# The first microseconds of a pairwise-interaction kernel: ids first on one DMA queue, one-hots begun with their ids alone, a second PSUM bank for two sets of fields, and seven products ahead of the data

## The chip, the core and the metric

The kernel runs on one core of a Trainium2 chip. The metric is the device time of one execution in microseconds, the median of several. The engines named are TensorE (PE, with PEld for its weight loads), VectorE (DVE), ScalarE (ACT), GpSimd (POOL) and SyncE (SP, which here only issues transfers). Transfers are issued by SP, ACT and POOL, each on a queue of its own (q1, q10 and q0 in the profile), and run on 16 DMA engines.

## What is computed

512 samples have 32 ids each. Every id picks a row of 64 numbers from its field's table. For each of the 496 pairs of fields, one row goes through a 64 x 64 matrix of the pair and is multiplied with the other, and the sum is one feature. A small network makes one number of 496 features and 16 dense inputs:

```python
e = jnp.stack([tbl_0[ids[:, 0]], tbl_1[ids[:, 1]], ...], axis=1)
p = emb_inputs[:, ROW]
q = emb_inputs[:, COL]
kp = jnp.einsum('bpj,ipj->bpi', p, kernel)
outputs = jnp.sum(kp * q, axis=-1)
h = jnp.concatenate([z, dense_ctx], axis=1)
h = jnp.maximum(h @ W_top1 + b_top1, 0.0)
h = jnp.maximum(h @ W_top2 + b_top2, 0.0)
y = h @ W_top3
```

## The kernel before

The 32 fields are taken in 16 stages of two. Stage l makes `e_pair[:, l]`, the two fields' rows turned so that the 64 numbers of each lie on partitions and the 512 samples along the free dimension. The stage's products follow ("forms" on PE into one of three PSUM slots, a multiplication on DVE into `prod`, and, eight tiles at a time, "sums" on PE into the bank `z_ps`). `steps()` writes the order of all this out by hand: `("fields", l)` stands before the last three products of stage l - 1 (FIELDS_AHEAD = 3), so PE comes to the fields of stage 5 while stage 4 is still being worked on. PE takes its instructions in that order and stops at the first whose data isn't there.

Fields are fetched in two ways.

- **Gathered** (stages 2 and 4 to 15): POOL issues eight indirect DMAs per stage (L322), four for each field, which pick the rows by `ids_sb`. Stages 4 to 7 go to `kept`, the others to a ring `gathered`. POOL begins when `ids_in` tells that the ids are there (L310). PE turns what has landed (`turn`, L498 to L511) into the bank `f_ps`, and ACT copies the bank to `e_pair` (L368).
- **One-hot** (stages 0, 1 and 3, six fields with tables of 1000 rows): for each set s of two fields SP loads the ids, spread to all partitions (L276), and the two tables (L280), all five DMAs on one semaphore `small_in[s]`. DVE makes eight one-hot blocks (L414). The table is split into three bf16 parts, whose sum is the f32 value: ACT copies the table to PSUM (`copy_table`, L341), DVE subtracts the upper part (L420), ACT copies the rest (`copy_rest`, L337), DVE subtracts again (L423). PE multiplies each part by the eight blocks (L492), 48 matmuls per set, into `f_ps`. One set waits for the copy of the set before out of that bank (L479).

The ids for the gathers are loaded by ACT (L329), and `row_no`, the numbers that the one-hots are compared with, behind them on the same queue (L330). After the three sets SP issues 13 loads of pair matrices (`k_sb`) and `k_diag`, then waits for the last one-hot set before it loads the network's weights into the same memory (L294 to L299).

Of the kernel before, what the change touches and what calls it, by code (L numbers as in the profile page):

```python
# [9 lines left out]
ALU = mybir.AluOpType  # L10
ACT = mybir.ActivationFunctionType

P = 128
FIELDS = 32
D = 64
# [14 lines left out]

PARTS = 3
ONE_HOT_BUFS = 2

H1, H2 = 512, 256
KC1, KC2, NC1, NC2 = 4, H1 // P, H1 // P, H2 // P
# [105 lines left out]
def build(nc, dense, ids, small_ids, row_numbers, tables, k_diag_pairs, k_pairs, w1, w2, b1, b2_w3, out):  # L141
# [28 lines left out]
    with ExitStack() as ctx:  # L170
# [3 lines left out]
        def sem(name):  # L174
            return ctx.enter_context(nc.semaphore(name))
# [42 lines left out]

        ids_in = sem("ids_in")
        row_no_in = sem("row_no_in")  # L220
        small_in = [sem(f"small_in{s}") for s in range(n_small)]
        gather_in = [sem(f"gather_in{i}") for i in range(GATHER_BUFS)]
        kept_in = [sem(f"kept_in{i}") for i in range(len(WIDE_K))]
# [30 lines left out]
        def upper(words):  # L254

            return words.bitcast(BF16)[:, 1::2]

        def slot_of(i):
            return slots[product_no[i] % PSUM_BUFS]

# [11 lines left out]

        @block.sync
        def _(sp):
            def load_small(s):
                sp.dma_start(ids_all[:, s, :], small_ids[s:s + 1, :].broadcast_to([P, 2 * B])).then_inc(small_in[s], 16)  # L276
                for f in (0, 1):
                    rows = tables[SMALL_FIELDS[2 * s + f]].rearrange("(p c) d -> p (c d)", c=SMALL_C)
                    for part in (slice(0, SMALL_EVEN), slice(SMALL_EVEN, SMALL_P)):
                        sp.dma_start(small[part, s, f * B:(f + 1) * B], rows[part, :]).then_inc(small_in[s], 16)  # L280

            def load_k(g):
                a, e = K_GROUPS[g]
                sp.dma_start(k_sb[:, a:e, :].rearrange("p n m -> p (n m)"),
                             k_pairs[:, a * P:e * P]).then_inc(k_in[g], 16)

            for s in range(n_small):
                load_small(s)
            load_k(0)
            sp.dma_start(k_diag[:].rearrange("p n m -> p (n m)"), k_diag_pairs).then_inc(k_diag_in, 16)  # L290
            for g in range(1, len(K_GROUPS)):
                load_k(g)

            sp.wait_ge(one_hots_used, n_small)  # L294
            sp.dma_start(w1_sb, w1.rearrange("(c p) n -> p c n", p=P)).then_inc(weights_in, 16)
            sp.dma_start(w2_sb, w2.rearrange("(c p) n -> p c n", p=P)).then_inc(weights_in, 16)
            sp.dma_start(b1_sb[:], b1).then_inc(weights_in, 16)
            sp.dma_start(early[:, rows_at:rows_at + 2 * H2], b2_w3.broadcast_to([P, 2 * H2])).then_inc(weights_in, 16)
            sp.dma_start(z_rows[:, :, WIDE_PAIRS:], dense.rearrange("p (t n) -> p t n", t=BT)).then_inc(dense_in, 16)  # L299
            sp.wait_ge(y_made, BT)  # L300
            sp.dma_start(out.rearrange("(p t) o -> p (t o)", t=BT), y_sb[:]).then_inc(y_out, 16)
            sp.wait_ge(y_out, 16)
# [23 lines left out]

        @block.scalar
        def _(act):
            act.dma_start(ids_sb[:].rearrange("p t f -> p (t f)"), ids).then_inc(ids_in, 16)  # L329
            act.dma_start(row_no[0:SMALL_P, :], row_numbers).then_inc(row_no_in, 16)  # L330
            groups_left = list(range(KC1 - 1))

            def copy_rest(s):
# [3 lines left out]
                nc.scalar.copy(rest[0:SMALL_P, s % ONE_HOT_BUFS, :], slots[s][0:SMALL_P, :]).then_inc(rest_copied, 1)  # L337

            def copy_table(s):
                act.wait_ge(small_in[s], 5 * 16)  # L340
                nc.scalar.copy(slots[s][0:SMALL_P, :], small[0:SMALL_P, s, :]).then_inc(table_copied, 1)  # L341

            for s in range(ONE_HOT_BUFS):
# [17 lines left out]
            for i in range(len(order) + LAG):  # L361
                if i < len(order) and order[i][0] == "fields":
                    l = order[i][1]
                    if l in one_hot_no:
                        act.wait_ge(one_hots_used, one_hot_no[l] + 1)
                    else:
                        act.wait_ge(fields_turned, gather_no[l] + 1)
                    nc.scalar.copy(e_pair[:, l, :], f_ps[:]).then_inc(e_made, 1)  # L368
                    act.wait_ge(e_made, l + 1)
                    if l >= 4:  # L370
                        act.wait_ge(mults_made, mults_by[order.index(("diagonal", l // 4 * 4 - 1))])
                    at, of, to = diagonal(l % 4)
                    factor = slice((1 - of) * D, (2 - of) * D)
                    nc.scalar.copy(e_diag[to * D:(to + 1) * D, at, :], e_pair[factor, l, :]).then_inc(e_diag_made, 1)  # L374
                    if ONE_HOT_BUFS - 1 + l in range(ONE_HOT_BUFS, n_small):
                        copy_rest(ONE_HOT_BUFS - 1 + l)
                if i - WIDE_LAG in wide_no:
                    row_sums(i - WIDE_LAG)
                if i == len(order):
                    act.wait_ge(z_rows_turned, 1)  # L380
                    nc.scalar.copy(z_sb[:, KC1 - 1, :], f_ps[:]).then_inc(z_rows_copied, 1)
                for g in groups_after.get(i, []):
                    if g + 1 == chunk_ends[groups_left[0]]:
                        kc = groups_left.pop(0)
                        act.wait_ge(sums_made, g + 1)
                        if kc == 0:
                            act.wait_ge(one_hots_used, n_small)
                        nc.scalar.copy(z_sb[:, kc, :], z_ps[:]).then_inc(z_copied, 1)
# [6 lines left out]
        def _(dve):  # L395
# [3 lines left out]
            nc.vector.memset(flat[0:D, 0:16 * 32:34], 1.0).then_inc(select_made, 1)  # L399
            nc.vector.memset(flat[D:P, 1:16 * 32:34], 1.0).then_inc(select_made, 1)  # L400

            def one_hots(s):
                dve.wait_ge(small_in[s], 5 * 16)
                if s == 0:
                    dve.wait_ge(row_no_in, 16)
                if s >= ONE_HOT_BUFS:
                    dve.wait_ge(one_hots_used, s - ONE_HOT_BUFS + 1)
                m = s % ONE_HOT_BUFS

                words = slots[s][0:SMALL_P, :]  # L410

                def some(cs):
                    for c in cs:
                        nc.vector.tensor_scalar(one_hot[m][0:SMALL_P, c, :], ids_all[0:SMALL_P, s, :],  # L414
                                                row_no[0:SMALL_P, c:c + 1], None,
                                                ALU.is_equal).then_inc(one_hots_made, 1)

                some(range(SMALL_C // 2))
                dve.wait_ge(table_copied, s + 1)
                nc.vector.tensor_tensor(words, words, upper(small[0:SMALL_P, s, :]), ALU.subtract).then_inc(rest_made, 1)  # L420
                some(range(SMALL_C // 2, SMALL_C))
                dve.wait_ge(rest_copied, s + 1)
                nc.vector.tensor_tensor(low[0:SMALL_P, m, :], words, upper(rest[0:SMALL_P, m, :]),  # L423
                                        ALU.subtract).then_inc(low_made, 1)

            def product(i):
# [23 lines left out]
                else:  # L450
# [2 lines left out]
                    nc.vector.tensor_tensor(to, ps[:], e_diag[:].rearrange("p n b -> p (n b)"),  # L453
                                            ALU.mult).then_inc(mults_made, 1)

            for s in range(n_small):
                one_hots(s)
            for i in products:
                product(i)
            dve.wait_ge(weights_in, 4 * 16)  # L460
# [13 lines left out]
        def _(pe):  # L474
            def one_hot_products(l):
                s = one_hot_no[l]
                pe.wait_ge(small_in[s], 5 * 16)
                if l > 0:
                    pe.wait_ge(e_made, l)  # L479
                m = s % ONE_HOT_BUFS  # L480
                parts = (upper(small[0:SMALL_P, s, :]), upper(rest[0:SMALL_P, m, :]), low[0:SMALL_P, m, :])
                for n, part in enumerate(parts):
                    if n == 1:
                        pe.wait_ge(rest_copied, s + 1)
                    if n == 2:
                        pe.wait_ge(low_made, s + 1)
                    for c in range(SMALL_C):
                        if n == 0:
                            pe.wait_ge(one_hots_made, SMALL_C * s + c + 1)
                        for f in (0, 1):  # L490
                            at = f * B + c * D
                            last = nc.tensor.matmul(f_ps[f * D:(f + 1) * D, :], part[:, at:at + D],  # L492
                                                    one_hot[m][0:SMALL_P, c, f * B:(f + 1) * B],
                                                    start=(n == 0 and c == 0),
                                                    stop=(n == PARTS - 1 and c == SMALL_C - 1))
                last.then_inc(one_hots_used, 1)

            def turn(l):  # L498
# [3 lines left out]
                else:  # L502
                    r = ring_no[l]
                    of = gathered[:, r % GATHER_BUFS, :, :, :]
                    pe.wait_ge(gather_in[r % GATHER_BUFS], 2 * BT * 16 * (r // GATHER_BUFS + 1))
                if l > 0:
                    pe.wait_ge(e_made, l)
                for t in range(BT):
                    rows = of[:, t, :, :].rearrange("p f d -> p (f d)")
                    last = nc.tensor.transpose(f_ps[:, t * P:(t + 1) * P], rows, ident[:])  # L510
# [72 lines left out]

            pe.wait_ge(ident_made, 1)
            pe.wait_ge(select_made, 3)
            for i in range(len(order) + LAG):
                if i == len(order):
                    turn_rows()
# [60 lines left out]
```

## Time and profile before

| | |
|---|---|
| Time, median of 3 runs | 227.45 us (227.22 to 227.62) |
| Profiled execution, its own time | 227.15 us |
| Its span, first to last instruction | 225.3 us |
| PE busy | 211.7 us (94%) |
| DVE busy | 165.1 us (73%) |
| ACT busy | 137.9 us (61%) |
| POOL busy | 100.3 us (45%) |
| DMA: q1 (SP) | 12.32 MB |
| DMA: q0 (POOL) | 3.41 MB |

Busy shares are means over the whole span. The change is made in the first 42 us, so its stretch is read by the timeline of each engine there, and the chain of waits tells which engine or transfer held the end at which time.

### The profile page before, as it was taken

What the parts mean: (1) busy time and instruction counts of PE and PEld (TensorE: products, weight loads), DVE (VectorE), ACT (ScalarE), POOL (GpSimd) and SP (SyncE); (2) the same over time, 40 slices, a digit from 0 to 9 for tenths busy, and PEclk for the clock granted to TensorE, in tenths of its full rate; (3) what the DMA queues carried; (4) which work ended last, traced back from release to release, by engine and by line L of the source; (5) the groups of instructions that cost most, each with busy time, mean ns of one, the idle gap of its engine ahead of it and who ended that gap; (6) DMA issues with size and microseconds to landing.
All of it is one profiled execution on the core that took longest, in us unless ns stands there. A gap on an engine that the chain in (4) does not pass through costs nothing.

```text
span 225.3 us, 4115 instructions
## 1 busy us (share of the span) xinstructions
PE 211.7 (94%) x1272; PEld 91.4 (41%) x1272; DVE 165.1 (73%) x171; ACT 137.9 (61%) x941; POOL 100.3 (45%) x110
## 2 busy tenths in 40 slices
PE   0498899999999999999999999999999999999995
PEld 0145452334435443344334454344344443333473
DVE  1699319777798878978798887998799788940053
ACT  2333522220899996865765499999999869921110
POOL 1777777777777777777777772000000000000000
PEclk9999999999999999999999999999999999999999
DMA  5999999411111111111111110000000000000000
GB/s 168 246 322 389 399 389 360 103 29 25 31 27 29 26 31 25 27 30 27 28 25 31 26 29 15 3 0 0 4 0 0 4 0 0 3 0 0 0 1 0
DMA packets 8957, 16.06 MB, mean 71 GB/s; under 512 B 3066, under 2 KB 3706, under 8 KB 8936
## 3 DMA queue, kind: packets, MB, share of 16 engines
q1 hardware_dynamic: 5334, 12.32, 16.4%
q0 software_dynamic: 3328, 3.41, 7.1%
q8 instruction: 10, 0.16, 0.3%
q10 hardware_dynamic: 274, 0.07, 0.2%
q14 instruction: 11, 0.09, 0.1%
HBM read 15.80 MB, written 0.00 MB: 70 GB/s over the span
## 4 chain that ended last, share of the span: by engine, by line
PE 80%; POOL 10%; DMA 5%; issue 3%; DVE 0%; DVEq 0%
PE slot L523 36%; PE z_ps L554 19%; PE slot L532 11%; POOL kept L322 7%; PE slot L570 6%; POOL gathered L322 4%; PE slot L604 3%; PE f_ps L510 3%; DMA kept<-tbl,ids_sb 2%; DMA ids_sb<-ids 2%; PE slot L539 1%; PE f_ps L581 0%; DVE slot L468 0%; DVE early L470 0%; DVEq L170 0%
## 5 line engine op out<-in xcount | busy, mean ns | idle before, releaser
L447 DVE TENSOR_TENSOR prod<-slot,e_pair 128x1024 f32<-128x1024 f32 x92 | 108.5, 1218 | 26.6 <-PE slot L523 26.5
L357 ACT ACTIVATE prod<-prod 128x64 f32<-128x64 f32 x448 | 107.2, 242 | 23.4 <-DVE prod L442 23.3
L523 PE MATMUL slot<-e_pair,k_sb 64*128 64x512 f32 x368 | 93.2, 615 | 0.0
L357 ACT ACTIVATION_READ_ACCUMULATOR prod<-prod 128x1 f32 x448 | 84.1, 188 | 0.0
L322 POOL DMA_INDIRECT gathered<-tbl,ids_sb x72 | 68.7, 955 | 26.0 <-issue 21.6
L523 PEld LDWEIGHTS slot<-e_pair,k_sb 64*128 64x128 f32 x368 | 31.5, 185 | 44.9 <-DVE prod L447 20.9
L554 PE MATMUL z_ps<-prod,select 128*32 128x512 f32 x384 | 46.2, 598 | 0.0
L442 DVE TENSOR_TENSOR prod<-slot,kept 128x1024 f32<-128x1024 f32 x28 | 34.1, 1217 | 3.3 <-PE slot L532 3.3
L322 POOL DMA_INDIRECT kept<-tbl,ids_sb x32 | 30.8, 964 | 9.8 <-issue 9.8
L532 PE MATMUL slot<-k_sb,e_pair 64*128 64x256 f32 x224 | 29.7, 383 | 0.0
L532 PEld LDWEIGHTS slot<-k_sb,e_pair 64*128 64x128 f32 x224 | 21.0, 186 | 15.6 <-DVE prod L447 6.7
L368 ACT COPY e_pair<-f_ps 128x512 f32<-128x512 f32 x16 | 9.2, 578 | 25.4 <-PE f_ps L510 15.2
L492 PE MATMUL f_ps<-early 125*64 125x512 bf16 x96 | 14.5, 470 | 9.2 <-DVE early L414 8.9
L554 PEld LDWEIGHTS z_ps<-prod,select 128*32 128x32 f32 x384 | 10.0, 109 | 30.5 <-issue 27.6
L570 PE MATMUL slot<-early 128*128 128x512 f32 x32 | 14.2, 595 | 0.0
L492 PEld LDWEIGHTS f_ps<-early 125*64 125x64 bf16 x96 | 6.8, 128 | 16.8 <-issue 11.7
L463 DVE TENSOR_SCALAR early<-slot,b_sb 128x512 f32<-128x512 f32 x2 | 1.5, 752 | 14.4 <-PE slot L570 14.4
L374 ACT COPY e_diag<-e_pair 64x512 f32<-64x512 f32 x16 | 9.9, 617 | 2.3 <-DVE prod L453 1.8
L414 DVE TENSOR_SCALAR early<-early,row_no 125x1024 bf16<-125x1024 int16 x16 | 6.7, 481 | 5.8 <-DMA early<-tbl 5.8
L570 PEld LDWEIGHTS slot<-early 128*128 128x128 f32 x32 | 5.9, 190 | 7.5 <-issue 7.5
L604 PE MATMUL slot<-early 128*128 128x256 f32 x32 | 7.1, 379 | 0.0
L510 PE MATMUL f_ps<-ident,gathered 128*128 128x128 f32 x36 | 5.9, 286 | 0.8 <-ACT e_pair L368 0.8
(32 smaller groups left out, 61.0 us busy)
## 6 DMA issues: line engine op xcount, KB each, us to landing
early<-tbl SPq DMA_DIRECT2D x6, 240.0 KB
gathered<-tbl,ids_sb POOLq DMA_INDIRECT x72, 2.4
early<-w SPq DMA_DIRECT2D x1, 1024.0 KB
k_sb<-k_pairs SPq DMA_DIRECT2D x1, 960.0 KB
k_sb<-k_pairs SPq DMA_DIRECT2D x1, 896.0 KB, 21.8
k_sb<-k_pairs SPq DMA_DIRECT2D x1, 832.0 KB, 20.0
early<-small_ids SPq DMA_DIRECT2D x3, 256.0 KB
k_sb<-k_pairs SPq DMA_DIRECT2D x2, 384.0 KB, 9.1
```

Source lines behind the costliest of these rows:

```text
L322: nc.gpsimd.indirect_dma_start(to[:, t, f, :], None, tables[field], bass.IndirectOffsetOnAxis(ap=ids_sb[:, t, field:field + 1], axis=0),). ...
L357: last = nc.scalar.activation(rows[:, c, j, p, :], rows[:, c, j, p, :], ACT.Copy, accum_out=z_rows[:, 2 * q + j, at:at + 1])
L374: nc.scalar.copy(e_diag[to * D:(to + 1) * D, at, :], e_pair[factor, l, :]).then_inc(e_diag_made, 1)
L442: nc.vector.tensor_tensor(to.rearrange("p (c j n) -> p c j n", c=2, j=2), ps[:].rearrange("p (c j n) -> p c j n", c=2, j=2), other.broadca ...
L447: nc.vector.tensor_tensor(to.rearrange("p (f b) -> p f b", f=2), ps[:].rearrange("p (f b) -> p f b", f=2), other, ALU.mult).then_inc(mults ...
L492: last = nc.tensor.matmul(f_ps[f * D:(f + 1) * D, :], part[:, at:at + D], one_hot[m][0:SMALL_P, c, f * B:(f + 1) * B], start=(n == 0 and c ...
L510: last = nc.tensor.transpose(f_ps[:, t * P:(t + 1) * P], rows, ident[:])
L523: last = nc.tensor.matmul(ps[:, f * B:(f + 1) * B], k_sb[rows, n, :], e_pair[rows, l, :], start=True, stop=True)
L532: last = nc.tensor.matmul(ps[:, at:at + WIDE_COLS], e_pair[rows, l, t * P:(t + 1) * P], weights, start=True, stop=True)
L554: last = nc.tensor.matmul(z_ps[32 * strip:32 * strip + 32, :], select[:, u, :], prod[:, product_no[i] % PROD_BUFS, half * B:(half + 1) * B ...
L570: last = nc.tensor.matmul(h_ps(n), w1_sb[:, kc, n * P:(n + 1) * P], z_sb[:, kc, :], start=(kc == K_ORDER[0]), stop=(kc == K_ORDER[-1]), sk ...
L604: last = nc.tensor.matmul(h_ps(NC1 + t)[:, 0:H2], h1_sb[:, kc, t * P:(t + 1) * P], w2_sb[:, kc, :], start=(kc == 0), stop=(kc == KC2 - 1))
```

## The change

SP issues the ids of the gathers first. The ids of set 0 move to ACT's queue, behind `row_no`. Each set's ids get a semaphore of their own (`small_ids_in`), and the one-hots wait for that alone; ACT's table copy and PE wait for the four table DMAs. On DVE the eight one-hots of set 0 come in a row, and three of the next set's come between the two subtractions of a set. Stages 1 and 3 come into `z_ps`, which is free until the first sums; set 1 then waits for no copy, and set 2 for that of stage 1. Ahead of the loop PE makes seven products of constants in `z_ps`, whose result is overwritten.

```diff
+ONE_HOTS_BETWEEN = 3
+FIRST_PRODUCTS = 7
...
+        def bank_of(l):
+            return z_ps if l in ONE_HOT_STAGES[1:] else f_ps
...
+            def load_small_ids(s):
+                sp.dma_start(ids_all[:, s, :],
+                             small_ids[s:s + 1, :].broadcast_to([P, 2 * B])).then_inc(small_ids_in[s], 16)
...
-            for s in range(n_small):
+            sp.dma_start(ids_sb[:].rearrange("p t f -> p (t f)"), ids).then_inc(ids_in, 16)
+            load_small(0)
+            for s in range(1, n_small):
+                load_small_ids(s)
                 load_small(s)
...
-            act.dma_start(ids_sb[:].rearrange("p t f -> p (t f)"), ids).then_inc(ids_in, 16)
             act.dma_start(row_no[0:SMALL_P, :], row_numbers).then_inc(row_no_in, 16)
+            act.dma_start(ids_all[:, 0, :], small_ids[0:1, :].broadcast_to([P, 2 * B])).then_inc(small_ids_in[0], 16)
...
-                act.wait_ge(small_in[s], 5 * 16)
+                act.wait_ge(small_in[s], 4 * 16)
...
-                    nc.scalar.copy(e_pair[:, l, :], f_ps[:]).then_inc(e_made, 1)
+                    nc.scalar.copy(e_pair[:, l, :], bank_of(l)[:]).then_inc(e_made, 1)
...
+            one_hots(0, range(SMALL_C))
             for s in range(n_small):
-                one_hots(s)
+                rest_part(s)
+                if s + 1 < n_small:
+                    one_hots(s + 1, range(ONE_HOTS_BETWEEN))
+                low_part(s)
+                if s + 1 < n_small:
+                    one_hots(s + 1, range(ONE_HOTS_BETWEEN, SMALL_C))
...
-                pe.wait_ge(small_in[s], 5 * 16)
-                if l > 0:
-                    pe.wait_ge(e_made, l)
+                pe.wait_ge(small_in[s], 4 * 16)
+                if s > 1:
+                    pe.wait_ge(e_made, ONE_HOT_STAGES[s - 1] + 1)
...
-                if l > 0:
-                    pe.wait_ge(e_made, l)
+                pe.wait_ge(e_made, max(f + 1 for f in range(l) if bank_of(f) is f_ps))
...
+            for _ in range(FIRST_PRODUCTS):
+                nc.tensor.matmul(z_ps[:, 0:B // 2], ident[:], select[:].rearrange("p s m -> p (s m)")[:, 0:B // 2],
+                                 start=True, stop=True)
```

The two queues at the start of the program, before: SP's first three rows, then ACT's first four.

```order
L276 DMA early<-small_ids 128x1024
L280 DMA early<-tbl 120x512
L280 DMA early<-tbl 5x512
L329 DMA ids_sb<-ids 128x128
L330 DMA row_no<-row_numbers 125x8
L341 ACT_TABLE_LOAD
L341 COPY slot<-early 125x1024 [waits small_in0]
```

The same rows of the change.

```order
L298 DMA ids_sb<-ids 128x128
L291 DMA early<-tbl 120x512
L291 DMA early<-tbl 5x512
L343 DMA row_no<-row_numbers 125x8
L344 DMA early<-small_ids 128x1024
L355 ACT_TABLE_LOAD
L355 COPY slot<-early 125x1024 [waits small_in0]
```

The ids of the gathers and the spread ids of set 0 have changed queues; the ids are now SP's first transfer, the spread ids ACT's second.

DVE behind its three memsets, sets 0 and 1, before:

```order
L414 TENSOR_SCALAR early<-early,row_no 125x1024 [waits row_no_in,small_in0]
L414 TENSOR_SCALAR early<-early,row_no 125x1024 x3
L420 TENSOR_TENSOR slot<-slot,early 125x1024 [waits table_copied]
L414 TENSOR_SCALAR early<-early,row_no 125x1024 x4
L423 TENSOR_TENSOR early<-slot,early 125x1024 [waits rest_copied]
L414 TENSOR_SCALAR prod<-early,row_no 125x1024 [waits small_in1]
```

And in the change:

```order
L424 TENSOR_SCALAR early<-early,row_no 125x1024 [waits row_no_in,small_ids_in0]
L424 TENSOR_SCALAR early<-early,row_no 125x1024 x7
L431 TENSOR_TENSOR slot<-slot,early 125x1024 [waits table_copied]
L424 TENSOR_SCALAR prod<-early,row_no 125x1024 [waits small_ids_in1]
L424 TENSOR_SCALAR prod<-early,row_no 125x1024 x2
L436 TENSOR_TENSOR early<-slot,early 125x1024 [waits rest_copied]
```

The first subtraction stands behind eight one-hots where it stood behind four, and the one-hots between the two subtractions belong to the next set.

PE's first rows, before:

```order
L492 MATMUL f_ps<-early 64x512 x48
L492 MATMUL f_ps<-prod,early 64x512 x48
L510 MATMUL f_ps<-ident,gathered 128x128 x4
L523 MATMUL slot<-e_pair,k_sb 128x512 x2
L492 MATMUL f_ps<-early 64x512 x48
```

And in the change:

```order
L606 MATMUL z_ps<-select,ident 128x256 x7
L512 MATMUL f_ps<-early 64x512 x48
L512 MATMUL z_ps<-prod,early 64x512 x48
L529 MATMUL f_ps<-ident,gathered 128x128 x4
L542 MATMUL slot<-e_pair,k_sb 128x512 x2
L512 MATMUL z_ps<-early 64x512 x48
```

Seven products are new in front, and two of the three sets have another bank; from here to the end PE's order is the one of before.

## Rows read from the trace of the kernel before

**Rows 1.** Page: busy time of each engine.

```profile
PE 211.7 (94%) x1272; PEld 91.4 (41%) x1272; DVE 165.1 (73%) x171; ACT 137.9 (61%) x941; POOL 100.3 (45%) x110
```

**Rows 2.** Chain that ended last: start us, us, what (22 gathers between).

```profile
0.74 4.81 DMA ids_sb<-ids
...
5.82 1.10 POOL gathered L322
...
35.98 5.56 DMA kept<-tbl,ids_sb
41.59 0.66 PE f_ps L510 x4
```

**Rows 3.** Timeline of POOL: start us, us, engine, line, operation.

```profile
45.96 0.94 POOL L322 DMA_INDIRECT kept<-tbl,ids_sb  x1 [0.30 <-issue]
...
75.92 0.94 POOL L322 DMA_INDIRECT gathered<-tbl,ids_sb  x1 [0.30 <-issue]
```

**Rows 4.** Timeline of PE: the turns of stages 6 and 9.

```profile
48.73 0.66 PE L510 MATMUL f_ps<-ident,kept 128*128 128x128 f32 x4
...
78.59 0.66 PE L510 MATMUL f_ps<-ident,gathered 128*128 128x128 f32 x4
```

**Rows 5.** DMA issues, 24 to 26.5 us: median us to landing.

```profile
kept<-tbl,ids_sb POOLq DMA_INDIRECT x3, 5.6
```

**Rows 6.** All gathers into `kept`, then into `gathered`, from issue to landing.

```profile
DMA to landing us min/median/max: 2.2/3.1/6.6
DMA to landing us min/median/max: 2.3/2.4/3.3
```

**Rows 7.** DMA queues, 1 to 2.7 us: packets, MB, share of 16 engines.

```profile
q1 hardware_dynamic: 60, 0.12, 28.9%
q10 hardware_dynamic: 34, 0.02, 3.8%
```

**Rows 8.** DMA queues, 2.7 to 4.6 us.

```profile
q1 hardware_dynamic: 239, 0.43, 71.3%
q10 hardware_dynamic: 239, 0.05, 15.8%
```

**Rows 9.** DMA issues, 222 us to the end.

```profile
y<-y_sb SPq DMA_DIRECT2D x1, 2.0 KB, 1.4
```

**Rows 10.** Timeline of DVE.

```profile
7.49 1.71 DVE L414 TENSOR_SCALAR early<-early,row_no 125x1024 bf16<-125x1024 int16 x4 [5.80 <-DMA early<-tbl]
...
26.36 1.23 DVE L423 TENSOR_TENSOR early<-slot,early 125x1024 bf16<-125x1024 f32 x1 [3.59 <-ACT early L337]
```

**Rows 11.** Timeline of ACT.

```profile
10.38 1.01 ACT L337 COPY early<-slot 125x1024 f32<-125x1024 f32 x1 [1.87 <-DVE slot L420]
```

**Rows 12.** Timeline of PE to the turn of stage 5.

```profile
8.12 1.92 PE L492 MATMUL f_ps<-early 125*64 125x512 bf16 x8 [8.12 <-DVE early L414]
10.79 7.26 PE L492 MATMUL f_ps<-early 125*64 125x512 bf16 x40 [0.74 <-DVE early L414]
18.77 5.37 PE L492 MATMUL f_ps<-prod,early 125*64 125x512 bf16 x48 [0.73 <-issue]
24.91 0.63 PE L510 MATMUL f_ps<-ident,gathered 128*128 128x128 f32 x4 [0.77 <-ACT e_pair L368]
...
26.91 5.37 PE L492 MATMUL f_ps<-early 125*64 125x512 bf16 x48 [0.31 <-issue]
...
37.66 1.92 PE L554 MATMUL z_ps<-prod,select 128*32 128x512 f32 x16
...
39.51 1.99 PE L523 MATMUL slot<-e_pair,k_sb 64*128 64x512 f32 x8
```

**Rows 13.** Timeline of PEld, two matmuls to a row.

```profile
15.91 0.18 PEld L492 LDWEIGHTS f_ps<-early 125*64 125x64 bf16 x2 [0.25 <-issue]
16.34 1.23 PEld L492 LDWEIGHTS f_ps<-early 125*64 125x64 bf16 x12 [0.25 <-issue]
```

**Rows 14.** Span and granted clock.

```profile
core 0: 225.3 us, clock 0.998
```

**Rows 15.** Chain that ended last: 16 products of 256 columns in f32.

```profile
215.61 6.92 PE slot L604 x32
```

More of the change, by code:

```diff
@@ L220, in build @@
         row_no_in = sem("row_no_in")
+        small_ids_in = [sem(f"small_ids_in{s}") for s in range(n_small)]
         small_in = [sem(f"small_in{s}") for s in range(n_small)]
@@ L274, in _ @@
         def _(sp):
+            def load_small_ids(s):
+                sp.dma_start(ids_all[:, s, :],
+                             small_ids[s:s + 1, :].broadcast_to([P, 2 * B])).then_inc(small_ids_in[s], 16)
             def load_small(s):
-                sp.dma_start(ids_all[:, s, :], small_ids[s:s + 1, :].broadcast_to([P, 2 * B])).then_inc(small_in[s], 16)
                 for f in (0, 1):
@@ L400, in _, with one_hots @@
             nc.vector.memset(flat[D:P, 1:16 * 32:34], 1.0).then_inc(select_made, 1)
-            def one_hots(s):
-                dve.wait_ge(small_in[s], 5 * 16)
+            def one_hots(s, cs):
+                dve.wait_ge(small_ids_in[s], 16)
                 if s == 0:
@@ L407, in one_hots, with rest_part, low_part @@
                     dve.wait_ge(one_hots_used, s - ONE_HOT_BUFS + 1)
-                m = s % ONE_HOT_BUFS
-                words = slots[s][0:SMALL_P, :]
[L412 to L418, printed above, removed]
+                for c in cs:
+                    nc.vector.tensor_scalar(one_hot[s % ONE_HOT_BUFS][0:SMALL_P, c, :], ids_all[0:SMALL_P, s, :],
+                                            row_no[0:SMALL_P, c:c + 1], None,
+                                            ALU.is_equal).then_inc(one_hots_made, 1)
+            def rest_part(s):
+                words = slots[s][0:SMALL_P, :]
                 dve.wait_ge(table_copied, s + 1)
                 nc.vector.tensor_tensor(words, words, upper(small[0:SMALL_P, s, :]), ALU.subtract).then_inc(rest_made, 1)
-                some(range(SMALL_C // 2, SMALL_C))
+            def low_part(s):
+                m, words = s % ONE_HOT_BUFS, slots[s][0:SMALL_P, :]
                 dve.wait_ge(rest_copied, s + 1)
@@ L491, in one_hot_products @@
                             at = f * B + c * D
-                            last = nc.tensor.matmul(f_ps[f * D:(f + 1) * D, :], part[:, at:at + D],
+                            last = nc.tensor.matmul(bank_of(l)[f * D:(f + 1) * D, :], part[:, at:at + D],
                                                     one_hot[m][0:SMALL_P, c, f * B:(f + 1) * B],
```

## The prediction

> **What bounds the kernel now.** The page comes first: PE is busy 211.7 of 225.3 us [rows 1], so in most of the span only less PE work, or PE work that starts earlier, can help. The chain of waits says where the rest is. It begins with the ids, which land 4.81 us after their issue, goes through 24 gathers on POOL (stages 2, 4 and 5) without a gap other than issue time, then through the landing of the last of them, and reaches PE only at 41.59 us, at the turn of stage 5. From there to the end it is PE work without a stop [rows 2]. So one number decides, the time at which PE passes the turn of stage 5, and every later microsecond follows it. Two things must be there at that point: PE itself, and the gathered fields. In this execution they come together: the chain's landing is at 41.54, and PE finished what stands ahead at 41.50, 39.51 + 1.99 [rows 12]. What arrives earlier on one side alone gains nothing.
>
> Next the timeline of POOL, for how far the gathers of later stages are ahead of PE. The last gather of stage 6 starts at 45.96 and that of stage 9 at 75.92 [rows 3]; PE turns them at 48.73 and 78.59 [rows 4], 2.77 and 2.67 us later. A gather lands a median 2.4 us after its issue once the loads are over [rows 6]. So stages 6 to 9 have 0.3 to 0.5 us to spare, and POOL needs 10 us for a stage (eight times 0.94 and 0.30). PE can't run ahead of POOL in this stretch: what it gains is what POOL gains plus at most these 0.3 us.
>
> **The change, part by part.**
>
> *Ids first on SP's queue.* This is the term that counts. POOL's first gather starts at 5.82, 0.28 us after the ids land at 5.54 [rows 2]. In the first microseconds ids and spread ids share the engines: by 2.7 us SP's queue has moved 60 packets and ACT's 34 [rows 7], and in the next 1.9 us both moved 239 [rows 8]. 274 packets are all that ACT's queue has, so its last left at about 4.6, and a landing came some 0.9 us later. Now the ids' 128 packets (one row of 512 B for each partition) are at the head of a queue that moved its first packet at about 1.5 us. At that queue's pace at the start, 60 packets in 1.2 us of 2 KB each, they take 2.6 us and land at 1.5 + 2.6 + 0.9 = 5.0, an earlier start of only 0.5 us. At the pace of ACT's queue later, 239 in 1.9 us, they take 1.0 and land at 3.4, 2.1 us earlier. No landing can be expected under the 1.4 us of the 2 KB output [rows 9], which would be 2.1 us, 3.4 earlier. The busy shares say that a 2 KB packet holds an engine 131 ns (28.9% of 16 engines for 1.7 us, over 60) and a 512 B one 30 ns, so I take a value near the fast end: landing at 3.85, **1.7 us earlier**. What runs against it in the meantime is `row_no` and then the spread ids on ACT's queue.
>
> The 24 gathers are the same, at the same pace, so the last of stage 5 starts at 35.98 - 1.7 = 34.3. Its landing took 5.56 us, since SP's loads are still running [rows 2]; gathers of 24 to 26 us took a median 5.6 [rows 5], the worst of all 6.6 [rows 6]. With 5.6 the fields land at 39.9, **1.7 us before 41.59**; with 6.6, only 0.7. The loads neither grow nor shrink, and the weights behind them are issued earlier but queue behind the same matrices, so I leave the landing time at 5.6.
>
> *What PE does before that.* The one-hots of set 0 now wait for spread ids alone. These are ACT's second issue, at about 1.3 us; they land no later than the 7.49 at which DVE began [rows 10], and no sooner than 1.3 + 1.4. I take 5.6, since 256 KB go out beside SP's tables, as they did before. DVE then has 24 one-hots of 0.42 us (four in 1.71) and six subtractions of 1.23 [rows 10]. Set by set: the eight one-hots end at 9.0, the first subtraction at 10.2, ACT's copy of 1.01 us [rows 11] at 11.3, the second subtraction at 12.7 (three one-hots of set 1 between), and the last subtraction of all ends at 24.2 where it ended at 27.59 [rows 10]. PE's three sets cost 5.37 us each at its faster pace [rows 12]: set 0 ends at 14.9 (before 18.05), set 1, with no wait for a bank, at 20.7 (24.14), set 2 at 27.9 (32.28). **PE would stand at the turn of stage 5 some 4.4 us earlier**, at 37.1, and wait 2.8 us for the gathers. So this part, as large as it is, is worth nothing beyond the 1.7 us; it only has to be at least 1.7.
>
> *Seven products ahead of the data.* In set 0 pairs of matmuls follow every 0.43 us, until 16.34 (one such step, from 15.91, is shown); then twelve weight loads fit in 1.23 [rows 13], and the next set's 24 pairs take 5.37, 0.22 each [rows 12]. 512 columns in 0.43 us is TensorE's level of 1.2 GHz, 0.22 that of 2.4, though the granted clock reads 0.998 for the whole run [rows 14]. Before the rise PE had worked since 8.12 with one pause of 0.74 us [rows 12]. The new products, 256 columns in f32, cost 0.43 us each at the higher level (16 in 6.92, [rows 15]), so 0.87 at the lower: at most 6.1 us from 1.8 on, over by 7.9, where PE waits for tables until about 7.5 anyway. Cost: 0 to 0.4 us of the 4.4. Gain, if they bring the rise: already in the 4.4. If they don't, set 0 pays 3.5 us more and PE's lead is 1.9; with the spread ids also as late as 7.49 the lead is gone. I give that pair of misses 4 in 100.
>
> *The bank and the wait counts.* `z_ps` is unused until the first sums at 37.66, after all three sets [rows 12]; no price. Stage 2's turn moves from 24.91 [rows 12] to about 20.7. The 24 gathers come every 1.31 us on average (30.16 over 23 steps), so its eighth starts at 4.1 + 9.2 = 13.3 and lands by 19.9 even at 6.6 us; no wait there.
>
> **Sum.** 1.7 us off the profiled execution's 227.15 is 225.45. That execution is 0.30 below the median of 227.45, so the forecast is **225.8 us**.
>
> **Rivals.**
>
> *The ids land no earlier.* Both queues feed the same engines, and in [rows 8] they moved packet for packet; if the ids stay interleaved with as much as before, the landing gains under 0.4 us and the time is 227.1 to 227.45. The Trainium skill, "DMA: Bandwidth & Descriptors", section "Issuing engines are not separate DMA queues", says that queues of different engines interleave on the same 16 DMA engines, and by that rule alone the exchange of queues saves issue time only. The trace agrees on the interleaving, but it also shows packets of ids and of spread ids alternating from 1.8 us on, and the spread ids are now issued 0.6 us later than the ids. Here also the case in which stage 5's landing takes 6.6 us and eats a small gain. Chance 0.09.
>
> *PE's whole lead counts.* If stage 5 landed by 37.1, the gain would be 4.4 and the time 223.05. That needs POOL 4.4 us earlier, more than an ids landing of 1.4 us allows. A part of it, 2.1 to 3.0 us of gain, is open. Chance for more than 2.6: 0.06.
>
> *Slower: the new wait costs PE its clock.* PE would now idle 2.8 us at the turn of stage 5. In the trace its longest pause after 16.34 is the 0.77 us before stage 2's turn [rows 12], and it kept the higher level through it; nothing longer is shown. If the level falls there, the climb back is priced by the first one: half pace from 8.12 to 16.34, 8.2 us, half of it lost, 4.1. The time would be 227.45 - 1.7 + 4.1 = 229.85. It decides from the point where the pause is long enough for a fall, and the larger PE's lead, the longer the pause. The Trainium skill, "TensorE: Matmul & The Clock Gate", section "HAM oscillation — how this bites in real kernels", tells of a kernel whose waits for DMA sent the array back to its slow level each time; no run here shows such a fall yet. Chance 0.06.
>
> **How the numbers follow.** Forecast (gathers decide, gain 0.5 to 2.6): 0.79; more than that 0.06; no earlier ids 0.09; slower 0.06. About 0.2%, 0.45 us, is what a measurement can tell from no change here. Faster is the first two, 0.85; same 0.09; slower 0.06. The range goes from a gain of 2.6 (ids at 3.2 us and the 0.3 us of stages 6 to 9) to one of 0.5 (slow ids, or 1.7 less a landing of 6.6): 224.8 to 226.95. It leaves out most of the last three cases.
>
> **What would show it.** POOL's first gather near 4.1 us (3.7 to 5.3); the last of stage 5 near 34.3. A wait of PE at the turn of stage 5 for the DMA into `kept`, of 1 to 4 us, where there was none. Set 2 ending near 28, with pairs at 0.22 us in set 0. From that turn on, the same chain of PE work, 182 us long. It would be wrong if the first gather moved and the turn of stage 5 did not, if PE waited for something else there, or if the pairs behind the wait ran at 0.43 us.

## The result and the profile after

The changed kernel takes 224.64 us (median of 4 runs, 224.47 to 224.73), the kernel before 227.33 us beside it (4 runs, 227.16 to 227.62). The ratio is 0.9878, with a 95% interval of 0.9865 to 0.989: faster by 1.2%, 2.7 us. The forecast was 225.8, its range ended at 224.8. The profiled execution took 224.67 us, 2.48 less than that of before.

The chain of waits of the changed kernel, in order of time (start us, us, what), at its head and where it passes from POOL to PE:

```profile
0.74 2.04 DMA ids_sb<-ids
2.78 0.28 issue
3.05 1.10 POOL gathered L336
...
33.67 5.43 DMA kept<-tbl,ids_sb
39.10 0.04 issue
39.14 0.66 PE f_ps L529 x4
39.80 1.92 PE slot L542 x8
```

It is the chain of [rows 2], earlier. The ids take 2.04 us instead of 4.81, the first gather starts at 3.05 instead of 5.82 (2.77 earlier), the last of stage 5 at 33.67 instead of 35.98 (2.31), it lands after 5.43 instead of 5.56, and PE turns stage 5 at 39.14 instead of 41.59, **2.45 us earlier**. The span is 222.9 instead of 225.3, 2.4 less, so all behind that turn only moved.

The timeline of PE in the changed kernel (start us, us, engine, line, operation, the pause before it and what ended it):

```profile
1.84 5.89 PE L606 MATMUL z_ps<-select,ident 128*128 128x256 f32 x14 [1.84 <-DVE select L414]
7.66 2.52 PE L512 MATMUL f_ps<-early 125*64 125x512 bf16 x16
11.96 3.65 PE L512 MATMUL f_ps<-early 125*64 125x512 bf16 x32 [1.78 <-ACT early L351]
15.44 5.68 PE L512 MATMUL z_ps<-prod,early 125*64 125x512 bf16 x48
22.90 5.37 PE L512 MATMUL z_ps<-early 125*64 125x512 bf16 x48
35.50 1.99 PE L542 MATMUL slot<-e_pair,k_sb 64*128 64x512 f32 x8
39.14 0.66 PE L529 MATMUL f_ps<-ident,kept 128*128 128x128 f32 x4 [1.66 <-DMA kept<-tbl,ids_sb]
```

Against [rows 12]: set 0's last 16 pairs take 3.65 us, 0.23 a pair, set 1 begins without a wait for a bank, set 2 ends at 28.27 instead of 32.28. PE is at the turn of stage 5 at 37.49 instead of 41.50, 4.0 us earlier, and there it waits 1.66 us for the gathers, where it waited less than 0.1 us before.

The timeline of DVE, the ends of its early work, against [rows 10]:

```profile
6.46 3.26 DVE L424 TENSOR_SCALAR early<-early,row_no 125x1024 bf16<-125x1024 int16 x8 [4.77 <-DMA early<-small_ids]
9.63 1.23 DVE L431 TENSOR_TENSOR slot<-slot,early 125x1024 f32<-125x1024 f32 x1
...
23.33 1.23 DVE L436 TENSOR_TENSOR early<-slot,early 125x1024 bf16<-125x1024 f32 x1 [1.45 <-ACT early L351]
```

The one-hots begin at 6.46 instead of 7.49, 1.0 us earlier, and the last subtraction ends at 24.56 instead of 27.59.

### The profile page after: what moved, and what is told of

The parts are those of the page before. It is cut to its first block, busy times and chain, and to the rows that moved or that the text cites. A ratio compares the mean times of both kernels' runs of the same rounds, so it can differ in the third digit from the quotient of the medians.

```text
span 222.9 us, 4144 instructions
## 1 busy us (share of the span) xinstructions
PE 214.5 (96%) x1286; PEld 93.6 (42%) x1286; DVE 165.2 (74%) x171; ACT 137.8 (62%) x941; POOL 100.9 (45%) x110
## 4 chain that ended last, share of the span: by engine, by line
PE 81%; POOL 11%; DMA 3%; issue 3%; DVE 0%; DVEq 0%
PE slot L542 37%; PE z_ps L573 19%; PE slot L551 12%; POOL kept L336 7%; PE slot L589 6%; POOL gathered L336 4%; PE slot L626 3%; PE f_ps L529 3%; DMA kept<-tbl,ids_sb 2%; PE slot L558 1%; DMA ids_sb<-ids 1%; PE f_ps L600 0%; DVE slot L488 0%; DVE early L490 0%; DVEq L173 0%
## 5 line engine op out<-in xcount | busy, mean ns | idle before, releaser
L336 POOL DMA_INDIRECT gathered<-tbl,ids_sb x72 | 69.1, 960 | 23.2 <-issue 21.6
L382 ACT COPY e_pair<-f_ps 128x512 f32<-128x512 f32 x14 | 8.1, 579 | 16.9 <-PE f_ps L529 16.8
L512 PE MATMUL f_ps<-early 125*64 125x512 bf16 x48 | 6.2, 385 | 1.8 <-ACT early L351 1.8
L606 PE MATMUL z_ps<-select,ident 128*128 128x256 f32 x14 | 5.9, 610 | 1.8 <-DVE select L414 1.8
L351 ACT COPY early<-slot 125x1024 f32<-125x1024 f32 x3 | 3.0, 1009 | 6.2 <-DVE slot L431 6.2
```

What stands on the lines that cost most here:

```text
L336: nc.gpsimd.indirect_dma_start(to[:, t, f, :], None, tables[field], bass.IndirectOffsetOnAxis(ap=ids_sb[:, t, field:field + 1], axis=0),). ...
L382: nc.scalar.copy(e_pair[:, l, :], bank_of(l)[:]).then_inc(e_made, 1)
```

## The experiments

Every kernel was run beside the kernel before on the same chip; its median there was 227.41, 227.26 and 227.24 us in the three batches (runs 1 to 4, 5 to 8, 9 to 12). The batches ran on different chips, so kernels of different batches are compared best by their ratios to the kernel before. The theory under test: **two things meet at the turn of stage 5, PE's early work and the gathers' landing, and the later one sets the end.** The rivals: the ids alone made the gain, or PE's earlier sets alone.

### 1. The ids first, alone (in the kernel before)

```diff
-            act.dma_start(ids_sb[:].rearrange("p t f -> p (t f)"), ids).then_inc(ids_in, 16)
...
+            sp.dma_start(ids_sb[:].rearrange("p t f -> p (t f)"), ids).then_inc(ids_in, 16)
             for s in range(n_small):
                 load_small(s)
```

> The kernel before with one edit: the ids of the gathers are SP's first transfer, nothing else moved. Theory (two things meet at the turn of stage 5, and the later decides): POOL's first gather starts near 3.0 us, the last of stage 5 near 33.5 and lands near 39, but PE still comes to that turn at 41.5 or up to 0.4 later, since set 0's tables stand behind 64 KB more; no wait for the gathers, and the time is 227.0 to 227.7, no gain. Rival (the ids alone made the gain): 224.5 to 225.0.

Measured: 226.65 us (226.0 to 226.96), ratio 0.9955 (0.9939 to 0.997). The timelines of POOL, then PE:

```profile
2.84 1.10 POOL L323 DMA_INDIRECT gathered<-tbl,ids_sb  x1 [1.38 <-DMA ids_sb<-ids]
...
33.53 0.94 POOL L323 DMA_INDIRECT kept<-tbl,ids_sb  x1 [0.31 <-issue]
```

```profile
39.52 1.99 PE L523 MATMUL slot<-e_pair,k_sb 64*128 64x512 f32 x8
41.44 0.66 PE L510 MATMUL f_ps<-ident,kept 128*128 128x128 f32 x4
```

In this execution (226.96) the gathers are as early as in the changed kernel and PE comes to the turn at 41.44, as before, without a pause. That is the theory; the rival, 225.0 at most, is excluded. The median, though, is 0.76 us lower than before, where the theory had said no gain: 0.35 us under its 227.0, a miss of that size. A possible reason is that PE alone sets the end here, so that executions in which PE is early gain, where in the kernel before they ran into the gathers. This is inferred from the spread (down to 226.0); no trace shows a faster execution.

### 2. Everything but the ids first (in the changed kernel)

```diff
-            sp.dma_start(ids_sb[:].rearrange("p t f -> p (t f)"), ids).then_inc(ids_in, 16)
...
+            act.dma_start(ids_sb[:].rearrange("p t f -> p (t f)"), ids).then_inc(ids_in, 16)
             act.dma_start(row_no[0:SMALL_P, :], row_numbers).then_inc(row_no_in, 16)
```

> The changed kernel with the ids back as ACT's first transfer, ahead of the row numbers and set 0's spread ids; all else of the change stays. Theory: the ids land at 4 to 5.5 us, the last gather of stage 5 starts at 34.9 to 36.4 and lands at 40.3 to 41.9; PE waits 2 to 4 us at the turn of stage 5, and the time is 226.0 to 227.6. Rival (PE's earlier sets made the gain): 224.5 to 225.0 or less. If the ids land as early as 3 us here too, only the spread ids' departure from in front of them counted, not the queue: then 224.6.

Measured: 226.81 us (226.1 to 229.83), ratio 0.9981 (0.9953 to 1.0009), no different from before, and inside the expectation. The profiled execution, 229.83, is the slowest of the ten. PE's early work is that of the changed kernel; the ids took 3.75 us. The chain, then the turn of stage 5 in PE's timeline, then a stretch behind it in the view of stretches (busy us of each engine; then granted clock, DMA share, GB/s):

```profile
0.74 3.75 DMA ids_sb<-ids
35.15 6.45 DMA kept<-tbl,ids_sb
```

```profile
41.64 1.11 PE L529 MATMUL f_ps<-ident,kept 128*128 128x128 f32 x4 [4.18 <-DMA kept<-tbl,ids_sb]
42.68 3.79 PE L542 MATMUL slot<-e_pair,k_sb 64*128 64x512 f32 x8
```

```profile
41.60:46.00 4.40, 4.36 (x12) 1.90 (x12) 1.19 (x1) 1.20 (x2) 3.49 (x4) 0.50 0.18 38
```

So neither half of the change makes the gain: PE's 4 us alone end in a wait of 4.18 us. And in this execution the wait cost more. Behind it the granted clock is 0.50, the level of 1.2 GHz; the four transposes take 1.11 us instead of 0.66 and the eight products behind them 3.79 instead of 1.99. The clock is 0.50 until 47 us and 1.00 again from 48. The rival that had been forecast for the slow side, a fall of the clock at this very turn, exists; behind the 1.66 us that the change left it did not come.

### 3. Without the seven products

```diff
-FIRST_PRODUCTS = 7
+FIRST_PRODUCTS = 0
```

> The changed kernel without the seven products in front. Theory: the second and third part of set 0 (16 pairs) run at 0.43 us a pair where they took 0.23, until the level rises; that is 1 to 3.2 us later for every later set, of which PE's wait of 1.66 us at the turn of stage 5 takes up its length. Time 224.6 to 226.2, most likely 225.3. Rival (the products are of no use, the level is up by then): 224.6, with pairs at 0.23 us in set 0.

Measured: 224.43 us (224.29 to 224.51), ratio 0.9867 (0.9842 to 0.9892): the changed kernel's time, 0.2 us under the expectation. PE's timeline:

```profile
11.67 5.46 PE L512 MATMUL f_ps<-early 125*64 125x512 bf16 x32 [0.94 <-ACT early L351]
...
38.91 0.66 PE L529 MATMUL f_ps<-ident,kept 128*128 128x128 f32 x4 [0.22 <-DMA kept<-tbl,ids_sb]
```

The 16 pairs take 5.46 us instead of 3.65. That the products make this difference is not shown: run 12 has an execution without them in which the pairs are nearly as fast as with them. PE still arrives 0.22 us ahead of the gathers, and nothing of the loss reaches the end.

### 4. The turns of stages 5 to 9 one product later

```diff
+            ahead = 2 if 4 <= l <= 8 else FIELDS_AHEAD
-            stage.insert(max(0, len(stage) - FIELDS_AHEAD), ("fields", l + 1))
+            stage.insert(max(0, len(stage) - ahead), ("fields", l + 1))
```

> The changed kernel with the turns of stages 5 to 9 one product later in the order (two instead of three products ahead of the next stage). Theory (PE now waits for gathers at the turn of stage 5, and stages 6 to 9 have 0.2 to 0.3 us to spare): PE does one more product of 1.06 us before each of these turns, its wait at stage 5 falls from 1.66 to about 0.6, and the time falls by about 1.0, to 223.6. Rival (the turn must be that early, because ACT's copy of the fields is then late for the next stage's first product): no gain or slower, 224.6 or more, with PE waiting for ACT's copies instead.

Measured: 224.44 us (223.81 to 224.75), ratio 0.9861 (0.9831 to 0.9892): a miss by 0.8. The expectation took it that PE's early work would run as in the changed kernel's profile. It did not:

```profile
7.90 2.54 PE L513 MATMUL f_ps<-early 125*64 125x512 bf16 x16 [0.96 <-DMA early<-tbl]
12.21 5.33 PE L513 MATMUL f_ps<-early 125*64 125x512 bf16 x32 [1.77 <-ACT early L352]
...
39.89 0.66 PE L530 MATMUL f_ps<-ident,kept 128*128 128x128 f32 x4
```

Behind a pause of 1.77 us, the same as the changed kernel's 1.78, the pairs soon ran at 0.43 us until 15.9. PE had also paused 0.96 us before its first pairs, which it does not in the changed kernel's profile. It came to the turn too late to wait for a gather, so the run neither shows nor refutes the gain from later turns. It led to run 7.

### 5. One bank for all sets

```diff
-            return z_ps if l in ONE_HOT_STAGES[1:] else f_ps
+            return f_ps
...
-                if s > 1:
-                    pe.wait_ge(e_made, ONE_HOT_STAGES[s - 1] + 1)
+                if l > 0:
+                    pe.wait_ge(e_made, l)
```

> The changed kernel with all three one-hot sets in the bank of the turns again, each waiting for ACT's copy of the set before. Theory (PE's early lead is used up to the gathers' landing, 1.66 us of it idle in the changed kernel's profile): set 1 starts at 18.9, behind the copy, where it started at 15.4, so PE comes to the turn of stage 5 about 3.3 us later, 1.6 after the landing; time 225.9 to 226.5. Rival (anything PE gains early beyond the ids is hidden): 224.6.

Measured: 227.06 us (226.58 to 229.66), ratio 1.001 (0.9981 to 1.004): the whole gain is gone, 0.6 us more than the upper end. PE's timeline in the profiled execution, which took 228.55:

```profile
18.71 7.06 PE L512 MATMUL f_ps<-prod,early 125*64 125x512 bf16 x48 [3.35 <-issue]
...
43.04 0.66 PE L529 MATMUL f_ps<-ident,kept 128*128 128x128 f32 x4
```

Set 1 waits 3.35 us for the bank, as expected. Here it then pays a second time, which was not expected: from 20.6 to 23.2 its pairs come every 0.43 us, and the set takes 7.06 instead of 5.68. That is the profiled execution, 1.5 us above the median; whether the others pay it too is not shown. The second bank is the part of PE's early work that the gain cannot do without.

### 6. DVE's order of before

```diff
-            one_hots(0, range(SMALL_C))
             for s in range(n_small):
+                one_hots(s, range(SMALL_C // 2))
                 rest_part(s)
-                if s + 1 < n_small:
-                    one_hots(s + 1, range(ONE_HOTS_BETWEEN))
+                one_hots(s, range(SMALL_C // 2, SMALL_C))
                 low_part(s)
-                if s + 1 < n_small:
-                    one_hots(s + 1, range(ONE_HOTS_BETWEEN, SMALL_C))
```

> The changed kernel with DVE's order of before (four one-hots, subtraction, four one-hots, subtraction, set by set), begun on the spread ids alone as in the change. Theory: counted through by the same durations, set 0 ends at 14.8 instead of 15.6 and set 2 at 27.9 instead of 28.3, so PE's arrival hardly moves and the gathers decide as before: 224.4 to 224.8. Rival (the new order of one-hots is a cause of the gain): 225.5 or more.

Measured: 225.0 us (223.93 to 226.39), ratio 0.9908 (0.9878 to 0.9938). That is 0.2 us above the expectation and 0.5 below the rival. In the profiled execution (225.31) PE comes to the turn earlier than in the changed kernel, at 36.8, and waits longer, for gathers that land at 39.73 instead of 39.10:

```profile
39.77 0.66 PE L526 MATMUL f_ps<-ident,kept 128*128 128x128 f32 x4 [2.97 <-DMA kept<-tbl,ids_sb]
```

Most of the gain is there without the new order of the one-hots (2.1 us by the ratio, where the changed kernel has 2.8), and in this profile the gathers decide, not PE. The seven times spread more than the changed kernel's: two are 226.19 and 226.39. Those two have a granted clock of 0.992 over the run and the others 1.0, but so have three of the changed kernel's four, at 224.47 to 224.73; the reason for the two is not shown.

### 7. Later turns, with a bridge of products

```diff
+                        if s == 0:
+                            constant_products(BRIDGE)
                         pe.wait_ge(rest_copied, s + 1)
```

`BRIDGE` is 4, `FIRST_PRODUCTS` 8, the turns as in run 4.

> The run with the turns one product later, plus eight instead of seven products in front and four more products of constants between the first and the second part of set 0, where PE paused 1.8 us and in that run went on at 0.43 us a pair for 3.7 us. Theory (that loss of pace made PE the later of the two there): pairs stay at 0.22 to 0.23, PE comes to the turn of stage 5 about 1.5 us earlier than in that run, and the time is 223.0 to 223.8, below the changed kernel. Rival (late copies by ACT or the order itself cost as much as the later turns give): 224.4.

Measured: 224.69 us (224.43 to 224.93), ratio 0.9891 (0.9875 to 0.9908). It is 0.9 us above the expectation, a miss again. The pairs stay at 0.23 us, and PE is at the turn at 38.02, with one product more done; but the gathers landed 6.33 us after their issue:

```profile
33.32 6.33 DMA kept<-tbl,ids_sb
```

```profile
39.70 0.66 PE L538 MATMUL f_ps<-ident,kept 128*128 128x128 f32 x4 [1.68 <-DMA kept<-tbl,ids_sb]
```

The landing of stage 5's last gather under SP's loads took 5.4 to 6.5 us in these runs; it varies by as much as the product of 1.06 us that was won. That made the loads the next thing to move.

### 8. The late loads held until stage 5 is copied

```diff
             for g in range(1, len(K_GROUPS)):
+                if g == 6:
+                    sp.wait_ge(e_made, 6)
                 load_k(g)
```

> The changed kernel with SP's loads of the matrices of stages 9 to 15, and all behind them, held until the fields of stage 5 are copied. Theory: the gathers of stage 5 land 2.4 to 3 us after their issue instead of 5.4, PE passes that turn at 37.5 without a wait, and then meets stages 6 to 9, which have 0.2 to 0.3 us to spare: it waits 1.4 to 1.6 us there instead, and the time is 224.2 to 224.6. Rival (only the landing under the loads' traffic holds PE up): 223.0.

Measured: 230.09 us (229.25 to 230.53), ratio 1.0113 (1.0086 to 1.0139), slower, and 5.5 us above the expectation. PE's timeline at the turns of stages 5 and 6:

```profile
37.37 0.66 PE L531 MATMUL f_ps<-ident,kept 128*128 128x128 f32 x4
...
49.90 1.11 PE L531 MATMUL f_ps<-ident,kept 128*128 128x128 f32 x4 [5.33 <-DMA kept<-tbl,ids_sb]
```

Stage 5 went as said, without a wait at 37.37. The loads, let go then, fell on stage 6, whose last gather took 6.26 us to land; PE waited 5.33 us and came back at half pace (1.11 us for the transposes). The traffic had been moved to a stage with no more room than the one relieved.

### 9. The loads held until stage 10 is copied

```diff
+                if g == 8:
+                    sp.wait_ge(e_made, 11)
```

> The changed kernel with SP's loads of the matrices of stages 11 to 15, and the weights behind them, held until the fields of stage 10 are copied; so none of stages 5 to 10 has its gathers under that traffic. Theory: stage 5 lands 2.4 to 3 us after issue and PE passes it at 37.5 without a wait; stage 6 then holds PE for 1.2 to 1.4 us, since its last gather starts at 43.5; the sum of both is 0.3 us less than in the changed kernel: 224.2 to 224.5. Rival (only stage 5's landing under traffic holds PE up): 223.0.

Measured: 224.32 us (224.21 to 224.53), ratio 0.9867 (0.9851 to 0.9884), inside the expectation. PE's timeline at stages 5 and 6:

```profile
37.25 0.66 PE L531 MATMUL f_ps<-ident,kept 128*128 128x128 f32 x4
...
45.99 0.66 PE L531 MATMUL f_ps<-ident,kept 128*128 128x128 f32 x4 [1.53 <-DMA kept<-tbl,ids_sb]
```

The wait of stage 5 is gone and stands, with 1.53 us, at stage 6, where the loads no longer are. The chain of waits now stays on POOL's gathers much longer and passes to PE only at the turn of stage 9:

```profile
73.47 2.52 DMA gathered<-tbl,ids_sb
```

So the gathers' pace over stages 5 to 9 is the bound here, as [rows 3] and [rows 4] had said, and not stage 5's landing alone.

### 10 and 11. Both, with the turns one and two products later

Run 10 is run 7 with the loads held as in run 9; run 11 has `ahead = 1` instead of 2 besides.

> The run with later turns and the bridge of products, plus the loads held to stage 10. Theory: no wait at stage 5 (PE there at 38.0), 0.5 us at stage 6 (landing at 45.7), none or little after; 223.2 to 223.6, the fastest so far. Rival (ACT's copies are the later thing once the turns are late): 224.4.

> The same with the turns of stages 5 to 9 two products later (one product ahead of the next stage instead of three). Theory by PE and gathers alone: no wait for a gather at all, 223.0. Rival (one product of 1.06 us doesn't cover the turn's way through ACT's copy, 0.6 us and what ACT has in front of it): PE waits for ACT's copies at several of these stages, and the time is 223.6 or more, above the run with the turns one product later.

Measured: run 10 223.49 us (223.24 to 223.83), ratio 0.9834 (0.9817 to 0.985), the fastest, 1.15 us below the changed kernel by the medians and 1.0 by the ratios. Run 11 225.1 us (224.93 to 225.29), ratio 0.9906 (0.9889 to 0.9922). PE's timeline, run 10 (stages 5 and 6), then run 11 (the first products of stages 8 and 9):

```profile
38.02 0.66 PE L540 MATMUL f_ps<-ident,kept 128*128 128x128 f32 x4
...
45.88 0.66 PE L540 MATMUL f_ps<-ident,kept 128*128 128x128 f32 x4 [0.66 <-DMA kept<-tbl,ids_sb]
```

```profile
70.41 1.14 PE L562 MATMUL slot<-k_sb,e_pair 64*128 64x256 f32 x8 [0.85 <-issue]
81.86 1.13 PE L562 MATMUL slot<-k_sb,e_pair 64*128 64x256 f32 x8 [1.05 <-issue]
```

With one product more in front PE waits for gathers 0.66 us, at the turn of stage 6. With two it waits in front of the next stage's first product; ACT's copies of these fields end at 70.31 and 81.76, just before. That is what the rival of run 11 said:

```profile
69.75 0.56 ACT L386 COPY e_pair<-f_ps 128x512 f32<-128x512 f32 x1
...
81.20 0.56 ACT L386 COPY e_pair<-f_ps 128x512 f32<-128x512 f32 x1
```

### 12. Ids and bank only

Run 6 with `FIRST_PRODUCTS = 0`.

> The changed kernel without the seven products and with DVE's order of before: what is left of the change are the ids first, the spread ids of set 0 on the other queue with a semaphore of their own, and the second bank. Theory: these carry the gain; PE comes to the turn of stage 5 within 1 us of the gathers' landing at 39.1, earlier or later; 224.4 to 225.3. Rival (the products or the order of the one-hots are needed beside them): 226.0 or more.

Measured: 225.16 us (224.12 to 226.84), ratio 0.9926 (0.9899 to 0.9954). That is inside the expectation. The profiled execution is the fastest, 224.12. PE's timeline, the last 20 pairs of set 0 and the turn of stage 5:

```profile
10.39 5.05 PE L509 MATMUL f_ps<-early 125*64 125x512 bf16 x40 [0.58 <-DVE early L424]
38.60 0.66 PE L526 MATMUL f_ps<-ident,kept 128*128 128x128 f32 x4 [1.36 <-DMA kept<-tbl,ids_sb]
```

The 20 pairs come every 0.25 us without any product in front, and PE waits 1.36 us for stage 5's gathers. The ids, the spread ids on the other queue with a semaphore of their own, and the bank are enough for most of the gain. The ids (run 2) and the bank (run 5) are each needed; the spread ids were not put back alone, so their share is not shown. Three of the eight times are 226.3 to 226.8; with run 6 that makes five of fifteen above 226 with DVE's order of before, where the sixteen of the changed kernel and of runs 3, 4 and 9, with the new order, are all under 224.8. That the new order keeps such executions away fits these numbers, but no trace shows what makes them.

## Why the prediction was wrong

**Place and mechanism: right.** The turn of stage 5 decides, the gathers are the later of the two there, PE's early work runs ahead (4.0 us, forecast 4.4) and ends in a wait (1.66, forecast 2.8), and all behind it moves as one. Runs 1 and 2 show it from both sides: the ids first alone gain 0.76 us, and all the rest alone 0.6, which is not clear of none; together they gain 2.7.

**The term that failed: the landing of the ids.** The prediction put it between 3.4 us and 5.0 and took 3.85, 1.7 us earlier than before. It was 2.78, 2.76 us earlier, below both ends and above only the bound from the 2 KB output [rows 9]. Each end was a sum of a first packet at 1.5 us, 128 packets at some pace, and 0.9 us from the last packet to the landing. **The step that failed is the pace**: 60 packets in 1.2 us for the slow end, 239 in 1.9 us, or 1.0 us for the ids, for the fast one. The DMA views of the changed kernel between 1.7 and 1.9 us, and between 1.9 and 2.1 (packets of all queues with their sizes; then each queue's packets, MB, share of 16 engines):

```profile
DMA packets 85, 0.02 MB, mean 90 GB/s; under 512 B 53, under 2 KB 85, under 8 KB 85
q1 hardware_dynamic: 32, 0.02, 28.7%
q10 hardware_dynamic: 53, 0.00, 13.2%
```

```profile
DMA packets 136, 0.04 MB, mean 212 GB/s; under 512 B 56, under 2 KB 136, under 8 KB 136
q1 hardware_dynamic: 90, 0.04, 70.3%
q10 hardware_dynamic: 46, 0.00, 12.8%
```

The ids' 128 packets of 512 B are the only ones from 512 B up to 2 KB. In these 0.4 us 32 + 80 = 112 of them moved, and the landing came 0.7 us after this stretch. That is more than twice the pace of the fast end. The smaller terms were off too: no packet of SP's queue moved before 1.7 us, and the 0.9 us at the end is more than was left. Both paces were read from stretches in which ids and spread ids moved together ([rows 7] and [rows 8]), with packets of 2 KB among them; they say nothing of short packets at the head of a queue with little beside it. The fast end should have gone on down to the output's 1.4 us.

**What took some of it back.** From the first gather to the last of stage 5 it took 30.62 us instead of 30.16, so 2.31 of the 2.77 us were left at the end of POOL's part, and the landing under load took 5.43 instead of 5.56. That is 2.44 us at the turn, against 1.7. The rest of the 2.69 in the medians, 0.2, lies within the spread of single runs on both sides.

**The range.** It allowed for a gain of 2.6, from ids at 3.2 us. With ids at 2.78 the true gain lay 0.1 us beyond. Chances: the more-than-2.6 case, held at 0.06, came true by that margin, through the ids and not through PE's lead.

**The rival that the ids land no earlier** did not come true. At the head of ACT's queue, beside SP's tables, the ids take 3.75 us (run 2); at the head of SP's queue, beside `row_no`, 2.04. The Trainium skill, "DMA: Bandwidth & Descriptors", section "Issuing engines are not separate DMA queues", says that the queues share the 16 engines and interleave on them. The trace agrees: between 2.8 and 3.0 us of run 2, 28 packets of ACT's queue moved beside 29 of SP's. The section also says that starting transfers from several engines saves only the time of issue; here the place of a small transfer is worth 1.7 us of its landing. Whether it is the queue or what runs beside it, no run separates.

**The slower rival** did not come true: the wait at the turn was 1.66 us and not 2.8, and PE kept its pace behind it. It is real all the same: the clock was halved behind waits of 4.18 us (run 2) and 5.33 us (run 8), though not behind 2.97 us (run 6). In run 2 the fall cost some 2.7 us, counted from the durations of the instructions up to 48.66 us against the same ones of the changed kernel; the prediction had priced it at 4.1. The Trainium skill, "TensorE: Matmul & The Clock Gate", section "HAM oscillation — how this bites in real kernels", tells of such a fall behind waits for DMA; these two runs agree.

**Set 0's own small terms.** The spread ids landed at 6.4 us (5.6 taken), the one-hots of set 0 ended at 9.7 (9.0), set 2 at 28.27 (27.9): late by less than the wait, so without effect.

## What to carry to other kernels

Where two chains meet in one instruction, an improvement of either alone shows little (0.8 and 0.6 of 2.7 us here); time both arrivals there, and expect the gain of the pair to be that of the slower one. A small transfer that starts a long chain is best tried at the head of a queue with little beside it, and its landing should be bounded from the shortest landing seen, not from the pace of a queue with larger packets. Moving traffic out of one stage's way only helps if the place where it goes has room: holding the loads of stages 9 to 15 until stage 5 was copied cost 5.4 us against the changed kernel, holding those of stages 11 to 15 until stage 10 changed it by no more than 0.3, and with later turns and the bridge the same hold won 1.2 (run 10 against run 7).

## What was not expected of the hardware

- The view of the granted clock does not show every slow stretch. In the kernel before it reads 0.998 for the run while pairs of 512 columns follow every 0.43 us until 16.34 [rows 13, 14]; in run 2 it reads 0.50 for a stretch of half pace.
- After a pause of nearly the same length the level was once kept (1.78 us, changed kernel, 0.23 us a pair after it) and once lost (1.77 us, run 4, 0.43 us a pair from about 12.9 to 15.9; there PE had also paused 0.96 us before its first pairs). After 2.97 us it was kept in run 6, and after 3.35 us it fell early in the set behind it in run 5. Without the products it rose before 11.6 us in run 12 and at 15.5 in run 3. What decides was not tried.
- The last gathers of stages 5 and 6 land in 5.4 to 6.5 us while SP's loads run, and in about 2.4 without them (2.44 in run 10 for stage 6).
